# Summing four blocks of layer 1 from gathered rows, with two slots of rows

## What was changed

Layer 1 gets a table of its own in HBM (rows of 512 f16 values, 1 KB), written from the high and low parts while the first sweep runs. Four blocks (19 to 22) are taken out of layer 1's sweeps and summed from gathered rows, in eight windows of nine rounds. Layer 2 keeps two gathered blocks, now 19 and 20 in place of 21 and 22. The slots for gathered rows go from three to two, in both layers. The edge count of the gathered blocks, used in a guard at the end of layer 0, is now added up from two batches.

```diff
-NGB = 2
+NG1 = 4
+NG2 = 2
...
-NGOT = 3
+NGOT = 2
...
-    loose = list(range(NB - 2 - NGB, NB - 2))
-    gathered = [[], [], loose]
+    loose = list(range(NB - 2 - NG1, NB - 2))
+    gathered = [[], loose, loose[0:NG2]]
...
                         parts_at = [batches[q][0] + 1 for q in range(len(batches)) if loose_part(q)]
-                        assert len(parts_at) == 1
                         dve.tensor_scalar(tot[:, NB + 1:NB + 2], tot[:, parts_at[0]:parts_at[0] + 1], -1.0, None,
-                                          ALU.mult).then_inc(v_tot, 1)
+                                          ALU.mult).then_inc(v_own, 1)
...
+                        dve.tensor_tensor(tot[:, NB + 1:NB + 2], tot[:, NB + 1:NB + 2],
+                                          tot[:, parts_at[-1]:parts_at[-1] + 1], ALU.subtract).then_inc(v_tot, 1)
...
             rcb_load(v)
             rcb_load(v + 1)
+            for k in range(2):
+                table_here(sp, a_hi1, v_lo1, 2, xcuts[k + 1])
+                table_store(sp, 1, wide, xcuts[k], xcuts[k + 1])
             for u in range(1, len(sweeps[1])):
...
                 if t + 1 < npair:
                     act_hi(wide, 2, 256, t + 1, t_pair, a_hi1)
+                if t == (xcuts[3] - 1) // 2 + 2:
+                    table_here(act, a_hi1, v_lo1, 2, xcuts[3])
+                    table_store(act, 1, wide, xcuts[2], xcuts[3])
+            table_here(act, a_hi1, v_lo1, 2, NA)
+            table_store(act, 1, wide, xcuts[3], NA)
```

More of the change, by code:

```diff
@@ L56, in gnn_program @@
     FULL = NA - 1
-    assert N % BD == 0 and GPS * NA <= 512 and NT * P <= EP and NB >= NGB + 4
+    assert N % BD == 0 and GPS * NA <= 512 and NT * P <= EP and NB >= NG1 + 4
     flat_pairs = pairs.rearrange("r c two -> (r c) two")
@@ L1092, in dve_layer0 @@
                         parts_at = [batches[q][0] + 1 for q in range(len(batches)) if loose_part(q)]
-                        assert len(parts_at) == 1
                         dve.tensor_scalar(tot[:, NB + 1:NB + 2], tot[:, parts_at[0]:parts_at[0] + 1], -1.0, None,
-                                          ALU.mult).then_inc(v_tot, 1)
+                                          ALU.mult).then_inc(v_own, 1)
+                        dve.wait_ge(v_own, own.up())
+                        for k in parts_at[1:-1]:
+                            dve.tensor_tensor(tot[:, NB + 1:NB + 2], tot[:, NB + 1:NB + 2], tot[:, k:k + 1],
+                                              ALU.subtract).then_inc(v_own, 1)
+                            dve.wait_ge(v_own, own.up())
+                        dve.tensor_tensor(tot[:, NB + 1:NB + 2], tot[:, NB + 1:NB + 2],
+                                          tot[:, parts_at[-1]:parts_at[-1] + 1], ALU.subtract).then_inc(v_tot, 1)
                         dve_norms(own)
```

## The program it belongs to

```python
def _mean_agg(x, src, dst, n):
    msg_sum = jax.ops.segment_sum(x[src], dst, num_segments=n)
    cnt = jax.ops.segment_sum(jnp.ones((src.shape[0], 1), x.dtype), dst, num_segments=n)
    return msg_sum / jnp.maximum(cnt, 1.0)

def _sage_conv(x, src, dst, Wl, bl, Wr):
    agg = _mean_agg(x, src, dst, x.shape[0])
    return agg @ Wl.T + bl + x @ Wr.T
...
h = jnp.maximum(_layernorm(x, axis=-1), 0.0)
h = jax.nn.relu(_batch_norm(_sage_conv(h, src, dst, Wl0, bl0, Wr0), gamma0, beta0))
h = jax.nn.relu(_batch_norm(_sage_conv(h, src, dst, Wl1, bl1, Wr1), gamma1, beta1))
h = _sage_conv(h, src, dst, Wl2, bl2, Wr2)
return x + jax.nn.log_softmax(h, axis=-1)
```

## The kernel as it stood

| | us |
|---|---|
| time, median of 3 runs (lowest, highest) | 1498.32 (1496.71, 1500.86) |
| the profiled execution's own time | 1495.46 |
| its span | 1493.7 |
| TensorE matmul busy (share of the span) | 1398.1 (94%) |
| VectorE, ScalarE, GpSimd busy | 545.3, 534.3, 285.5 |
| chain that ended last, TensorE's share | 87% |
| from 700 to 1150 us, in layer 1: TensorE busy, DMA share | 450.0 of 450.0, 0.38 |
| from 1225 to 1440 us, in layer 2: TensorE busy, DMA share | 213.47 of 215.0, 0.92 |

### Its profile

One profiled execution on the slowest core, in us unless ns is written; L12 is line 12 of the kernel. 1 busy time (PEld: TensorE's weight loads), 2 busy tenths in 40 slices (PEclk: granted clock), 3 DMA queues, 4 the chain that ended last, 5 costly groups with the idle time before them and its releaser, 6 DMA issues.

```text
span 1493.7 us, 31217 instructions
## 1 busy us (share of the span) xinstructions
PE 1398.1 (94%) x13761; PEld 869.2 (58%) x13761; DVE 545.3 (37%) x1001; ACT 534.3 (36%) x866; POOL 285.5 (19%) x266
## 2 busy tenths in 40 slices
PE   1399999999999999999999999999999899999996
PEld 1277777777777775554545555454547764444444
DVE  6978777777778743100000000000000211222213
ACT  4887878787878847200000000000000330000001
POOL 3422141314040100000000000000000015666630
PEclk9999999999999999999999999999999999999998
DMA  5244445545454432434343333333331479998982
GB/s 162 94 182 165 162 171 192 192 184 196 176 194 168 172 132 83 136 133 140 136 158 133 136 124 135 134 135 129 136 127 47 114 264 328 321 326 322 320 299 74
DMA packets 73813, 258.79 MB, mean 173 GB/s; under 512 B 12544, under 2 KB 42296, under 8 KB 70456
## 3 DMA queue, kind: packets, MB, share of 16 engines
q1 hardware_dynamic: 62860, 238.64, 45.0%
q0 software_dynamic: 7600, 16.45, 3.7%
q10 hardware_dynamic: 3212, 1.63, 0.4%
HBM read 171.85 MB, written 84.83 MB: 172 GB/s over the span
## 4 chain that ended last, share of the span: by engine, by line
PE 87%; ACT 6%; DVE 3%; issue 2%; DMA 1%; POOL 0%; DVEq 0%; ACTq 0%; SPq 0%
PE bank L1568 32%; PE cells L1568 17%; PE bank L1150 16%; PE cells L1142 7%; PE bank L1165 4%; PE bank L1168 4%; PE bank L1571 2%; ACT ring L653 2%; ACT junk L601 2%; PE bank L1910 1%; PE cells L1649 1%; DMA parts<-in_pairs_dram,last_i 1%; PE cells L1193 1%; PE cells L1638 0%; DVE hots L881 0%
## 5 line engine op out<-in xcount | busy, mean ns | idle before, releaser
L1568 PE MATMUL bank<-ring,parts 128*128 128x500 f16 x2254 | 497.1, 373 | 0.4 <-DVE parts L1623 0.4
L653 ACT CAST ring<-cells 128x980 f16<-128x980 f32 (+1 forms) x325 | 337.7, 1057 | 97.6 <-PE cells L1142 91.9
L1568 PEld LDWEIGHTS bank<-ring,parts 128*128 128x128 f16 x2254 | 213.3, 96 | 243.2 <-issue 1.6
L1150 PE MATMUL bank<-ring,parts 128*128 128x250 f16 (+1 forms) x2450 | 318.4, 272 | 2.3 <-ACT ring L653 2.3
L517 POOL DMA_INDIRECT hots<-table,src_i x148 | 140.4, 948 | 779.3 <-DMA table<-parts 706.5
L1568 PE MATMUL cells<-ring,parts 128*128 128x500 f16 x1176 | 251.3, 372 | 0.0
L881 DVE TENSOR_TENSOR hots<-iotas,tab 128x980 f16<-128x980 f16 (+3 forms) x262 | 245.3, 994 | 5.3 <-ACT tab L617 5.3
L1150 PEld LDWEIGHTS bank<-ring,parts 128*128 128x128 f16 (+1 forms) x2450 | 216.1, 98 | 34.1 <-ACT ring L653 3.1
L1695 ACT ACTIVATE Z<-bank,vec 128x250 f32<-128x250 f32 x48 | 19.9, 466 | 530.1 <-PE bank L1168 530.1
L1568 PEld LDWEIGHTS cells<-ring,parts 128*128 128x128 f16 x1176 | 112.5, 96 | 134.8
L961 DVE BATCH_NORM_STATS2 st<-Z 128x6 f32<-128x250 f32 x96 | 35.5, 411 | 391.7 <-ACT Z L1695 361.6
(11 more groups left out here) (198 smaller groups left out, 770.1 us busy)
## 6 DMA issues: line engine op xcount, KB each, us to landing
ring<-c_blocks SPq DMA_DIRECT2D x132, 750.0 KB, 4.4
c_blocks<-ring SPq DMA_DIRECT2D x25, 3062.5 KB, 10.7
ring<-c_blocks SPq DMA_DIRECT2D x44, 812.5 KB, 6.0
rcb<-rc_row SPq DMA_DIRECT2D x73, 125.0 KB, 7.9
Z<-in_x_dram SPq DMA_DIRECT2D x4, 768.0 KB, 6.0
out_dram<-rows_i SPq DMA_DIRECT2D x24, 128.0 KB, 7.4
hots<-table,src_i POOLq DMA_INDIRECT x148
table<-parts SPq DMA_DIRECT2D x2, 768.0 KB
```

The lines of the kernel that those rows point to most:

```text
L653: act.copy(blk[c % 2][:, :, :].rearrange("p a (d g) -> p a d g", d=GD)[:, :, :, GPS * i:GPS * i + n], cells[t % 2][:, :, 0:n * NA].rearran ...
L1150: return pe.matmul(bank[b][:, 0:BD], view[0:r, a, part, m * P:m * P + P], blk[s][0:r, a, :], start=(a, part) == (0, 0), stop=(a, part) == ...
L1568: ins = pe.matmul(bank[b][:, 0:2 * BD].rearrange("p (s d) -> p s d", s=2), lhs, ring[0:r, :, BD * a:BD * a + BD], start=(a, part) == (0, 0 ...
```

## Forecast, written ahead of the run

TensorE was taken to bound the kernel in layer 1, where it never waits. Sweeps -84, rounds +33, turning +3 and waits +5 gave about -43 us: 1455 us, range 1438 to 1476.

## Timing with the edit

Faster: a run takes 2.8% less time than it did.

The changed kernel takes 1455.38 us (median of 8 runs, 1452.12 to 1460.55), the kernel before in the same session 1496.62 us: a ratio of 0.9722, 95% interval 0.9706 to 0.9737, 41 us less. The profiled execution's span went from 1493.7 to 1453.6 us.

A forecast was written before the change was run, and what follows sets the result against it.

The forecast's parts named there:

- The sweeps saved: Layer 1, TensorE: four blocks leave the sweeps, two sweeps of 196 matmuls at 0.214 us, saving 83.8 us.
- The rounds: Layer 1, TensorE: 72 rounds of gathered-row matmuls at 0.3 to 0.6 us each add 22 to 44 us.
- Turning eight windows: Layer 1: turning the eight windows of gathered sums adds some 3 us.
- The gathers do not hold TensorE in layer 1: Layer 1: some 13 us from release to use, 6 for waiting and issuing; up to 6 us waiting for its table.
- Two slots in layer 2: Layer 2: 11.7 us from release to use, 6 of issue plus the landing on busy queues; 0 to 8 us allowed.
- The start of the gathers: GpSimd, gathers for a round: it starts issuing about 1.1 us after the slot's release.
- The way to the other side: Landings of 8 us or more hold TensorE each round, both layers, some 90 us; kernel near 1545 us; slower 0.05.

## Afterwards

### Why the prediction was right

Forecast were 1455 us, from a sum of -84 + 33 + 3 + 5 = -43 us; measured were 1455.38 us, 41 us less than before. The main cause is TensorE's work in layer 1: two sweeps of two blocks left it, about 81 us, and the 72 rounds that replace them cost less than half of what went. With those rounds and their gathers left out the kernel took 1417.21 us; with the rounds on TensorE but no gathers in layer 1 it took 1452.18 us. Point by point:

- **The sweeps saved.** Forecast: 2 x 196 matmuls of 0.214 us, 83.8 us. Measured: with no rounds in layer 1, that layer went from 620.7 to 541.3 us, and 1.7 us of turning (the transposes of the gathered sums) were in it still, so about 81 us. A row of sums runs at 0.211 us a matmul from start to start, so 392 of them are 82.7 us. It holds because TensorE did not wait in that layer before: 450.0 us busy of 450.0.
- **The rounds.** Forecast: 22 to 44 us, from the half as wide rounds of layer 2, middle 33. Measured: 32.5 us, the difference of layer 1 with and without them. Of it 25.7 us stand between a round's start and the next instruction's, and the rest is about 0.1 us that the sums lose ahead of each round. The price of 0.31 us that the range was built on was a busy time: from start to start the 36 rounds of layer 2 took 8.6 us before and not 11.0. What the sums lose ahead of a round was not in it, and the two errors nearly cancel.
- **Turning eight windows.** Each window's gathered sums are turned by two transposes on TensorE. Forecast 3 us, measured 2.4 for the eight.
- **The gathers do not hold TensorE in layer 1.** Forecast: some 13 us from release to use, 6 of them for waiting and issuing, the rest enough for a landing; up to 6 us where the layer waits for its table. Measured: 4.0 us of waits in four places, 1.5 of them ahead of the first round. With no gathers there layer 1 was 4.0 us shorter, while the DMA engines' share fell from 0.57 to 0.33: beyond the waits, no cost of the traffic shows on TensorE.
- **Two slots in layer 2.** Forecast 0 to 8 us, measured 3.0 (321.1 to 324.1 us); with three slots in the changed kernel that layer took 320.1 us. There the rounds need their rows about 11.6 us after the release, and the longest wait, 2.0 us, arose when GpSimd paused for 2.75 us among a round's gathers and the last one landed 6.35 us after its start. For the waits of both layers the sum had 5 us; they came to 7.0.
- **The start of the gathers.** The forecast let GpSimd start about 1.1 us after the release. That figure is GpSimd's idle time before the gather, and it was idle ahead of the release too. In the kernel before, a round starts at 1251.16 us, and the first gather into its slot at 1251.74 us, 0.6 us later:

```profile
1251.16 0.29 PE L1193 MATMUL cells<-hots,tab 128*32 128x256 f16 x4
```

- **The way to the other side.** Named were landings of 8 us or more, which would have held every round. With one slot, over the 74 of 108 rounds that waited for their rows, it took 2.4 to 6.6 us from the start of the last gather to the round. That kernel took 1747.43 us, 292 us more: 199 us of it are waits, and for 93 us TensorE was busy longer with the same matmuls, at a granted clock that was 0.89 on average from 620 to 900 us. So the second slot's margin is real, and it is thin.

That 1455 was met to 0.4 us is luck. The 43 us were taken from 1498.32 us; in the session of the result the kernel before took 1496.62 us and the gain was 41.2 us. That the terms come out so close is in part luck too, since the range of the rounds' cost alone was 22 us wide; what the sum got right is that each term was taken where it is paid, on TensorE. The memory traffic would have told the opposite: it rose from 258.79 to 291.13 MB.

### What to carry to other kernels

Where one engine is busy all the time, count its instructions: a change that gives it fewer is worth the difference in start-to-start time, and traffic or work on other engines costs only what reaches it as a wait. For a ring of buffers, compare the time between release and use on the consumer with start, issue and landing on the producer, at the slowest landing to see whether there are waits and at the typical one for their sum. Here some 12 us lay between release and use. On the other side stood 0.6 us to a round's first gather, 3.75 to its last, and 2.4 to 6.6 to the rows' use where a round waited, some 7 to 11 us. So two slots were nearly free, a third was worth 4 us, and one slot cost 292 us. A group's busy time counts overlaps twice when two kinds of matmul alternate (the rounds' 41.6 us of busy time were 34.2 from start to start), so cost such a change by start-to-start times.

### What the runs showed of the hardware

With one slot, TensorE's granted clock was a mean 0.89 from 620 to 900 us, where the changed kernel had 1.00 from 620 to 1120. In layer 0, which the slots do not touch, it was 1.00 with one slot too.

```profile
620.00:900.00 280.00, 229.21 (x1020) 106.04 (x1018) 17.53 (x41) 9.28 (x28) 120.11 (x127) 0.89 0.46 152
```

The columns are those of the windows above; the clock is the third number from the end. A mean of 0.89 lies between the two levels (1.2 and 2.4 GHz), so the engine was at the lower one for part of the time: after a wait of 6.17 us, 28 sums lasted 7.71 us instead of 6.09. So a wait can cost more than its length: over the whole kernel TensorE's busy time rose by 93.6 us (1352.8 to 1446.4) beside 199 us more of waits. The Trainium skill (TensorE: Matmul & The Clock Gate, "What's actually happening") says that activity is what releases the throttle; the trace agrees, with 0.89 among the waits and 1.00 without them. With two slots the waits, at most 2.0 us each, left the clock of both layers' windows at 1.00.

GpSimd sometimes pauses between two gathers of a run with no releaser in the trace, 1.61, 3.93 and 2.75 us in the changed kernel against the usual 0.30. In the kernel before, with 148 gathers where this one has 444, the longest is 1.07 us. The one of 2.75 us, in layer 2 at a DMA share of 0.91, lay between the second and the third of the four gathers that TensorE then waited for longest in that layer (1.97 us). What causes these pauses stays open; no run here was made for it.
